# Units of attention of half an image's queries over all heads, in a two-layer vision tower

## What was changed

A unit is now half of an image's queries (360) over all eight heads, where it was all 720 queries over four heads. Its 12 steps are two groups of four heads by six blocks of keys. The 48 maxima of a unit go by eight heads, three query blocks each; row maxima are split and turned for pairs of heads, where it was for one head. A score matmul waits for its head's rows at the first block of its group. In the table of TensorE's steps, one mean stands a step later.

```diff
--- before.py
+++ after.py
@@ -196,7 +196,7 @@
     {"mean.0": (0, 0), "mean.1": (0, 1), "var.0": (2, 0), "var.1": (3, 0), "q.0": (3, 1), "qp.0": (4, 0),
      "k.0": (4, 1), "kp.0": (5, 0), "v.0": (5, 1), "q.1": (6, 0), "qp.1": (6, 1), "k.1": (7, 0), "kp.1": (7, 1),
      "v.1": (8, 0)},
-    {"out.0": (-2, 0), "mean.0": (-2, 0), "var.0": (-1, 1), "q.0": (1, 0), "k.0": (2, 0), "out.1": (2, 1),
+    {"out.0": (-2, 0), "mean.0": (-1, 0), "var.0": (-1, 1), "q.0": (1, 0), "k.0": (2, 0), "out.1": (2, 1),
      "mean.1": (4, 0), "var.1": (4, 1), "v.0": (5, 1), "q.1": (6, 1), "k.1": (7, 0), "v.1": (8, 1)},
     {"out.0": (-2, 0), "mean.0": (-1, 0), "var.0": (0, 1), "out.1": (2, 1), "mean.1": (4, 0), "var.1": (5, 0),
      "tokens.0": (6, 1), "tokens.1": (8, 0), "gate": (9, 1), "rank": (12, 1), "move.0": (18, 1), "move.1": (20, 1),
@@ -263,8 +263,8 @@
 GATE_STEPS, HOT_STEP, SLOT_STEP, EXPERT_STEP = 21, 6, 15, 21
 
 
-def row_uses(u, heads):
-    return [f"rows{u}.{j}.{hf}" for j in heads for hf in range(2)]
+def row_uses(u, pairs):
+    return [f"rows{u}.{j}.{e}" for j in pairs for e in range(2)]
 
 
 def step_uses(u, s):
@@ -305,8 +305,8 @@
             for name in step_uses(u, s):
                 use(name)
     for u in range(UNITS):
-        for qh in range(2):
-            use(f"o{u}.{qh}", "O")
+        for g in range(NG):
+            use(f"o{u}.{g}", "O")
     names = {"tokens": "tokens.{n}.{i}", "resid": "resid.{n}.{i}", "gate": "gate.{i}", "rank": "rank.{i}",
              "move": "move{n}.{i}"}
     for u in range(UNITS + 4):
@@ -651,21 +651,20 @@
 
             def out_half(l, i, hf):
                 use = f"out{l}.{i}.{hf}"
-                a = l - 1
-                u = (a * B + i) * NG + NG - 1
-                pe.wait_ge(on_ready, u * 2 + hf + 1)
+                u = ((l - 1) * B + i) * 2 + hf
+                pe.wait_ge(on_ready, (u + 1) * NG)
                 free(use)
                 for g in range(NG):
-                    last = mm(half(use), K[f"o{a}"][:, g, :], on[g][:, cols(hf)], start=(g == 0), stop=(g == NG - 1))
+                    last = mm(half(use), K[f"o{l - 1}"][:, g, :], on[g][:, cols(hf)], start=(g == 0), stop=(g == NG - 1))
                 last.then_inc(full["CV"], 1)
 
             def maxima(u, n):
 
-                i, a, g = unit(u)
+                i, a, qh = unit(u)
                 pair, hf = divmod(n, 2)
-                h, qb = GH * g + pair // NB, pair % NB
+                h, qb = pair // HB, HB * qh + pair % HB
                 use = f"max{u}.{n}"
-                if n % HEAD_MAXIMA == 0:
+                if n % (2 * HB) == 0:
                     pe.wait_ge(stacked[h], (chain_no(i, a) + 1) * STACK_IN)
                 free(use)
                 mm(half(use)[0:KB, :], stack[i][0:SROWS, 0, h, qb * KB:(qb + 1) * KB],
@@ -676,32 +675,32 @@
                 if (u, j) == (0, 0):
                     pe.wait_ge(minus_ready, 1)
                 pe.wait_ge(rowmax_part, (u * GH + j + 1) * PART_STEPS)
-                for hf in range(2):
-                    use = f"rows{u}.{j}.{hf}"
+                for e, use in enumerate(row_uses(u, [j])):
                     free(use)
                     for b in range(HB):
-                        last = mm(bank(use)[SROWS:C, b * KB:(b + 1) * KB], rmp[:, j * NB + HB * hf + b, :], minus[:],
+                        last = mm(bank(use)[SROWS:C, b * KB:(b + 1) * KB], rmp[:, j * NB + HB * e + b, :], minus[:],
                                   tile_position=(0, SROWS))
                     last.then_inc(full[slot(use)], 1)
 
             def scores(u, s, j):
 
-                i, a, g = unit(u)
-                qh, kb = divmod(s, NB)
+                i, a, qh = unit(u)
+                g, kb = divmod(s, NB)
                 use, h = f"s{u}.{s}.{j}", GH * g + j
                 if s == 0:
                     pe.wait_ge(ones_ready, i + 1)
-                    for name in row_uses(u, [j]):
-                        pe.wait_ge(read[slot(name)], filled(name))
+                if kb == 0:
+                    name = f"rows{u}.{h // 2}.{h % 2}"
+                    pe.wait_ge(read[slot(name)], filled(name))
                 free(use)
                 mm(half(use)[0:KB, :], stack[i][:, 1, h, kb * KB:(kb + 1) * KB],
                    stack[i][:, 0, h, cols(qh)]).then_inc(full[slot(use)], 1)
 
             def weighted(u, s):
 
-                i, a, g = unit(u)
-                qh, kb = divmod(s, NB)
-                use = f"o{u}.{qh}"
+                i, a, qh = unit(u)
+                g, kb = divmod(s, NB)
+                use = f"o{u}.{g}"
                 if kb == 0:
                     free(use)
                 for j in range(GH):
@@ -918,10 +917,10 @@
 
             def rows(u, j):
 
-                i, a, g = unit(u)
-                for hf, use in enumerate(row_uses(u, [j])):
+                i, a, qh = unit(u)
+                for e, use in enumerate(row_uses(u, [j])):
                     act.wait_ge(full[slot(use)], filled(use))
-                    nc.scalar.activation(stack[i][SROWS:C, 0, GH * g + j, cols(hf)], half(use)[SROWS:C, :],
+                    nc.scalar.activation(stack[i][SROWS:C, 0, 2 * j + e, cols(qh)], half(use)[SROWS:C, :],
                                          ACT.Copy).then_inc(read[slot(use)], 1)
 
             def exps(u, s, j):
@@ -931,14 +930,14 @@
                 act.wait_ge(full[slot(use)], filled(use))
                 nc.scalar.activation(P[n % NP][:, j % 2, :], half(use)[0:KB, :], ACT.Exp, scale=SCALE).then_inc(read[slot(use)], 1)
 
-            def evac_out(u, qh):
-                k = u * 2 + qh
+            def evac_out(u, g):
+                k = u * NG + g
                 act.wait_ge(pv_done, (k + 1) * 2 * NB)
                 act.wait_ge(on_ready, k)
-                nc.scalar.activation(o_sb[:], half(f"o{u}.{qh}"), ACT.Copy).then_inc(read["O"], 1)
-
-            def invert_sums(u, qh):
-                k = u * 2 + qh
+                nc.scalar.activation(o_sb[:], half(f"o{u}.{g}"), ACT.Copy).then_inc(read["O"], 1)
+
+            def invert_sums(u, g):
+                k = u * NG + g
                 tables("exp")
                 act.wait_ge(sums_ready, k + 1)
                 nc.scalar.activation(sums[:], sums[:], ACT.Ln).then_inc(sums_log, 1)
@@ -1139,8 +1138,8 @@
                     whole, other = (rm[u % 2][:, pairs, hf] for hf in range(2))
                     nc.vector.tensor_tensor(whole, whole, other, ALU.max).then_inc(maxima_ready, 1)
 
-            def spread_sums(u, qh):
-                dve.wait_ge(read["O"], filled(f"o{u}.{qh}"))
+            def spread_sums(u, g):
+                dve.wait_ge(read["O"], filled(f"o{u}.{g}"))
                 hold(dve)
                 nc.vector.stream_shuffle(sums[:], o_sb[:], [HD + r % HD for r in range(32)]).then_inc(sums_ready, 1)
 
@@ -1395,14 +1394,14 @@
                 hold(pool)
                 nc.gpsimd.tensor_tensor(part_of(2, hf), qk[:, :, cols(hf)], part_of(1, hf), ALU.subtract).then_inc(low_ready, 1)
 
-            def scale_out(u, qh):
-
-                k, p = u * 2 + qh, u // NG - 1
+            def scale_out(u, g):
+
+                (i, a, qh), k, p = unit(u), u * NG + g, u // 2 - 1
                 pool.wait_ge(inverse_ready, k + 1)
                 if p >= 0:
                     pool.wait_ge(full["CV"], filled(f"out{p // B + 1}.{p % B}.{qh}"))
                 hold(pool)
-                nc.gpsimd.tensor_tensor(on[u % NG][:, cols(qh)], o_sb[:], sums[:], ALU.mult).then_inc(on_ready, 1)
+                nc.gpsimd.tensor_tensor(on[g][:, cols(qh)], o_sb[:], sums[:], ALU.mult).then_inc(on_ready, 1)
 
             pool.wait_ge(cleared, CLEARED)
             hold(pool)
```

## What the kernel has to compute

```python
h = tok(x)                                   # 7x7 convolution, stride 3: 16 images, 720 tokens of 128
h = h + attn(layernorm(h))                   # attention 1: 8 heads of 16, rotary q and k
h = h + ffn(layernorm(h))

# in both attentions, for each image (the second has no rotary turn):
scores  = einsum('bqhd,bkhd->bhqk', q, k) / sqrt(16)
weights = softmax(scores)                    # the row maximum is over all 720 keys
attn    = einsum('bhqk,bkhd->bqhd', weights, v).reshape(b, s, 128) @ Wo + bo

# ffn: a second attention, a layernorm, then one expert of eight per token
h = layernorm(x + o);  idx = argmax(softmax(h @ gate_W + gate_b))
out = (gelu(h @ W1[idx] + b1[idx]) @ W2[idx] + b2[idx]) * gate_weight
```

## The kernel as it stood

| | us |
|---|---|
| median of 3 runs (lowest, highest) | 530.89 (528.84, 532.06) |
| the profiled execution, its own time | 531.91 |
| its span on the profiled (slowest) core | 530.1 |
| spans of the 8 cores | 523.0 to 530.1 |
| TensorE matmuls busy | 466.1 (88%) |
| VectorE / ScalarE / GpSimd busy | 320.4 / 282.5 / 139.9 |

### One profiled run, no edit

One profiled execution on the slowest core, in us unless ns is written; L12 is line 12 of the kernel. 1 busy time (PEld: TensorE's weight loads), 2 busy tenths in 40 slices (PEclk: granted clock), 3 DMA queues, 4 the chain that ended last, 5 costly groups with the idle time before them and its releaser, 6 DMA issues.

```text
span 530.1 us, 9525 instructions; the slowest of 8 cores (523.0 to 530.1 us)
## 1 busy us (share of the span) xinstructions
PE 466.1 (88%) x3026; PEld 314.3 (59%) x3026; DVE 320.4 (60%) x694; ACT 282.5 (53%) x684; POOL 139.9 (26%) x265
## 2 busy tenths in 40 slices
PE   6999999999999799999899998999898588861993
PEld 3998999998655344454444454444443237751983
DVE  3767337288688388686685875977763015670462
ACT  5301110100666767878777798677776465731551
POOL 3120200201533222135111343122124002352353
PEclk9999999999999999999999999999999597996897
DMA  7963601232000234301335002359301500017010
GB/s 204 279 209 84 148 1 47 46 68 56 1 1 2 43 72 95 81 1 20 70 70 131 1 1 54 71 95 204 73 2 36 124 20 6 25 47 147 25 32 24
DMA packets 22883, 36.01 MB, mean 68 GB/s; under 512 B 6092, under 2 KB 17260, under 8 KB 22738
## 3 DMA queue, kind: packets, MB, share of 16 engines
q1 hardware_dynamic: 21426, 32.31, 27.3%
q0 software_dynamic: 1408, 3.09, 2.1%
HBM read 23.45 MB, written 6.30 MB: 56 GB/s over the span
## 4 chain that ended last, share of the span: by engine, by line
PE 66%; DVE 11%; ACT 6%; issue 6%; DMA 5%; POOL 3%; DVEq 1%; SPq 1%; ACTq 0%; POOLq 0%
PE ring L596 28%; PE O L596 21%; PE CV L596 17%; DVE rm L1131 5%; DMA tile_rows<-sorted_rows 2%; ACT P L932 2%; DMA sorted_rows<-tok_rows,slots 1%; POOL sorted_rows L1453 1%; PE CV L764 1%; DMA raw<-x 1%; DVE y_rows L1268 1%; DMA stack_second<-parts 1%; DVE w_tile L1251 1%; DVEq L1247 1%; POOL qk L1390 1%
## 5 line engine op out<-in xcount | busy, mean ns | idle before, releaser
L1131 DVE TENSOR_REDUCE rm<-ring 120x1 f32<-120x360 f32 x384 | 183.6, 526 | 69.4 <-PE ring L596 64.8
L932 ACT ACTIVATE P<-ring 120x360 f32<-120x360 f32 x384 | 152.7, 473 | 49.5 <-PE ring L596 42.3
L596 PE MATMUL ring<-stack_second 96*120 96x360 bf16 (+1 forms) x384 | 100.4, 338 | 10.1 <-ACT P L932 4.7
L596 PE MATMUL ring<-big 96*120 96x360 bf16 (+1 forms) x384 | 99.3, 328 | 3.4 <-ACT big L924 1.3
L596 PEld LDWEIGHTS ring<-stack_second 96*120 96x120 bf16 (+1 forms) x384 | 48.1, 135 | 63.0 <-issue 33.6
L596 PEld LDWEIGHTS ring<-big 96*120 96x120 bf16 (+1 forms) x384 | 49.0, 133 | 42.8 <-issue 25.3
L596 PE MATMUL O<-x_parts,wch 128*128 128x360 f32 x196 | 60.5, 371 | 0.0
L1373 POOL CAST rmp<-rm 120x6 bf16<-120x6 f32 x96 | 20.2, 210 | 142.9 <-DVE rm L1140 110.0
L596 PE MATMUL CV<-x_parts,wch 128*128 128x360 f32 x196 | 52.9, 346 | 0.0
L596 PE MATMUL O<-P,v_second 120*32 120x360 f32 x384 | 40.9, 498 | 1.8 <-ACT P L932 1.8
L964 ACT ACTIVATE P<-ring,b 128x120 f32<-128x120 f32 x104 | 29.0, 362 | 24.9 <-PE ring L596 24.8
(11 more groups left out here) (146 smaller groups left out, 556.9 us busy)
## 6 DMA issues: line engine op xcount, KB each, us to landing
raw<-x SPq DMA_DIRECT2D x8, 594.0 KB, 5.0
big<-parts SPq DMA_DIRECT2D x96, 45.0 KB, 2.1
stack_second<-parts SPq DMA_DIRECT2D x96, 45.0 KB, 2.1
w<-c_w SPq DMA_DIRECT2D x16, 256.0 KB, 6.0
sorted_rows<-c_empty SPq DMA_DIRECT2D x2, 1572.2 KB, 20.9
tile_rows<-sorted_rows SPq DMA_DIRECT2D x4, 483.8 KB, 8.4
raw<-x SPq DMA_DIRECT2D x3, 540.0 KB, 3.8
big<-w_conv SPq DMA_DIRECT2D x2, 640.0 KB, 7.8
```

What stands on the lines that cost most here:

```text
L596: return nc.tensor.matmul(out_ap, lhsT, rhs, start=start, stop=stop, skip_group_check=True, **kw)
L932: nc.scalar.activation(P[n % NP][:, j % 2, :], half(use)[0:KB, :], ACT.Exp, scale=SCALE).then_inc(read[slot(use)], 1)
L1131: nc.vector.tensor_reduce(rm[u % 2][:, n // 2, n % 2:n % 2 + 1], half(use)[0:KB, :], AX.X, ALU.max).then_inc(read[slot(use)], 1)
```

## On the chip

New time over old: 1.012, so slower.

| | before | changed |
|---|---|---|
| median us (lowest, highest), 4 runs each | 531.12 (528.84, 532.06) | 536.94 (535.91, 538.85) |
| ratio to the kernel before, 95% interval | | 1.012 (1.0075 to 1.0165) |
| profiled execution: own time / span of the slowest core | 531.91 / 530.1 (core 6) | 538.85 / 537.1 (core 0) |

The account below looks back on a forecast made before the run. The prediction took TensorE to set the pace in attention, working in order and waiting for heads' transfers. It summed 11 us lost and 3 us given back to net 8 us: 539 us, range 533 to 546.

Parts of the forecast that it names:

- 11 us lost: TensorE in attention: waits for heads' transfers, landing every 4.0 us but wanted every 3.2 us, cost 11 us over three units.
- 4 us in the unit after 182 us: Maxima after 182.6 us: first head already waited for 2.0 us, so no head start; 7 x (4.0 - 3.4) = 4 us lost.
- 3.5 us in each of the next two: Units whose maxima begin at 255.5 and 328 us: head 7 wanted at 277.9, landing at 281.5, about 3.5 us lost each.
- nothing lost during the convolution: Maxima made during the convolution: six take 4.1 us, so waiting for heads' transfers costs nothing there.
- 3 us given back: TensorE: waits for ScalarE's copies into the stacks (1.3 + 0.7 us) go, and a later mean removes part of 1.6 us.
- the way to no slowdown: Waits for heads only replace TensorE's other waits, transfers issue evenly ahead: 3 us lost against 3 gained, 531 us; within 1%: 0.26.

## Review

### Why the prediction was right in direction and size, and where its terms were off

**The cause.** The kernel is slower because TensorE waits for the heads' transfers. A stack is filled head by head by six transfers of 45 KB on one queue, which issues one each 0.66 us, a head each 4.0 us; the new units ask for all eight heads, one per six maxima, which take 3.2 us where nothing holds them up. TensorE's waits for these transfers, mean of the cores, went from 1.6 to 10.1 us. With two of the six transfers of a head moved to GpSimd's queue, and every step of TensorE, VectorE and ScalarE left in place, they went away but for one of some 2.4 us for the first head of a stack. The attention stretch fell from 271.4 to 263.7 us; the same edit made that of the kernel before 1.0 us longer (265.2 to 266.2). As whole kernels the two then took 533.39 and 533.82 us: the 5.8 us between them were gone. So the pace of the transfers, and not the new order itself, costs the time.

**Forecast: 539 us, 8 us up; measured 536.94, 5.8 us up** (ratio 1.012, 1.0075 to 1.0165).

**Forecast: 11 us lost, as 4 us in the unit after 182 us and 3.5 us in each of the next two.** The places were right, the size a little high. On core 6 of the changed kernel the waits for heads are 6.5, 2.6 and 2.6 us; less the 2.0 us that the first had before, 9.7 us, and 8.5 us in the mean of the cores. So the first of the three was under-rated by 0.5 us and the two later ones over-rated by 0.9 us each.

```profile
PE ring L596 <- DMA stack_second<-parts: 6.5, 6, 2.3
```

```profile
PE ring L596 <- DMA big<-parts: 2.6, 3, 1.1
```

(TensorE's waits on core 6 of the changed kernel, 170 to 215 us and 245 to 292 us.)

The sum took the lateness of the last head as the time lost. The lateness came as forecast: on core 6 the seventh head after the first is met 26.2 us behind the first maxima, where seven times 3.2 us are 22.4. But the waits that the list gives for it are only 2.6 us:

```profile
257.02 0.32 PE L596 MATMUL ring<-big 96*120 96x360 bf16 x1
...
283.27 0.13 PEld L596 LDWEIGHTS ring<-big 96*120 96x120 bf16 x1 [0.42 <-DMA big<-parts]
```

The arithmetic also had two slips: by its own terms head 7 lands at 253.8 + 28.0 = 281.8 us and not at 281.5, and 7 x (4.0 - 3.4) is 4.2, so that its terms give 12 us and not 11.

The Trainium skill, page "DMA: Bandwidth & Descriptors", section "Rules for kernel authors", says that a transfer below 64 KB is mostly overhead and that small ones should be joined. The trace agrees: at 45 KB each the queue moved 68 GB/s with the transfer engines 0.36 busy.

**Forecast: nothing lost during the convolution,** where six maxima take 4.1 us. Right: no wait for a head is listed there.

**Forecast: 3 us given back,** by rows of the row maxima that are wanted only six steps into a unit, and by a mean that stands a step later. The waits went, 4.2 us of them. What that is worth is known less well: with both undone the whole kernel took 2.5 us more (539.45 us; 3 us is within its noise), its attention in one profiled execution 1.5 us more, and the waits for heads shrank by 1.5 us. So the two terms may not be added in full: where a supply sets the pace, a hold-up removed elsewhere can come back in part as a longer wait for the supply. With two queues, where hardly anything waits for heads, the change was 2.5 us ahead in the attention.

**Forecast as the way to no slowdown: the waits for heads only take the place of others.** That did not happen in the changed kernel. It happened when the maxima of odd units were begun two steps later: waits for heads 10.1 to 2.5 us, but 3.2 us more for exponentials, 3.0 us for a residual and 1.8 us for an evacuation on the slowest core, and 534.70 us, 2.2 us less than the changed kernel. Begun a step sooner, the kernel took 544.05 us.

**Not forecast:** the attention stretch grew by 6.2 us where the waits account for 8.5 - 4.2 = 4.3. Where the other 1.9 us lie is open. The clock is not the cause: on one core the granted clock fell to 0.63 of full speed over 8 us after the stops, but in the mean of the cores less was lost to the clock than before (8.6 against 9.8 us over 172 to 448 us). Open too is which part of the second queue's edit costs 3.9 us behind the last store.

### What to carry to other kernels

When units of work are cut another way, count not only the instructions but how soon and how fast each unit asks for each piece of its input, and set that beside the pace at which the queue issues it: here 3.2 us wanted against 4.0 us given, for eight heads in a row, was the loss. A relief on the same engine need not count in full beside a shortage of supply. To test a supply, change the supply and leave the demand in place; moving the demand in time moves it onto other work, and the run then tells little.

### What the runs showed of the hardware

- The queue of SyncE issued these transfers at one pace, one of 45 KB per 0.66 us, with or without others in flight beside it, and it was not their bytes that held it: right behind them it issued loads of 256 KB 0.48 us apart. While GpSimd's queue issued a third of them the two moved 106 GB/s at an engine share of 0.57, against 68 GB/s at 0.36 for SyncE's queue alone (the changed kernel with two queues on core 6, then with one on core 0, each over one stack):

```profile
core 6: us, PE busy (x) PEld busy (x) DVE busy (x) ACT busy (x) POOL busy (x), PEclk, DMA share, GB/s
248.40:267.00 18.60, 17.16 (x121) 7.98 (x119) 11.85 (x29) 14.86 (x39) 12.04 (x28) 1.00 0.57 106
```

```profile
core 0: us, PE busy (x) PEld busy (x) DVE busy (x) ACT busy (x) POOL busy (x), PEclk, DMA share, GB/s
252.00:284.00 32.00, 28.43 (x201) 13.18 (x200) 22.34 (x54) 22.96 (x60) 7.53 (x23) 1.00 0.36 68
```

  The Trainium skill, page "DMA: Bandwidth & Descriptors", section "Issuing engines are not separate DMA queues", says that issuing from several engines saves only the sequencer's time, usually small beside the transfer. Here that time is the limit, 0.66 us a transfer, and saving it was worth 7.7 us of attention.
- A plain transfer from GpSimd took 0.50 us of that engine, the indirect ones 0.99 us.
- With direct transfers on GpSimd's queue, and the eight semaphores that came with them, 9.9 to 10.0 us passed from the last store's start to the end of the program, against 6.0 to 6.1 us without, long after the last of them had landed. Which of the two does it is not shown.
